# The last linear layer as seven block products, and a repeated weight tile made once and copied

## What was changed

W_one is computed as W_gate and W_up are: its four 256x256 blocks become seven block products with combined weights (S1 to S4, made by VectorE) and combined inputs (T1 to T4 of x after the down product, also made by VectorE), each split into hi and lo. Each block product serves two 128-row halves j and 512 tokens. Partial sums are added into the residual rows by VectorE (`add_one`) as products end. The residual rows' lo parts are made in halves, all of `t_product` runs after the first two block products, and the order and banks of the output pieces are new. All four chunks of W_one load before the residual's second load. Second, the lo part of the short chunk's weights is subtracted for one pair of sequences only, and ScalarE copies it to the other three.

```diff
-        one_at = [2 * SLOT - 2 * H, 2 * SLOT - H, H, 0]
+        one_at = {A11: 2 * SLOT - 2 * H, S1: 2 * SLOT - H, S2: 0, S3: H, S4: 2 * H, A22: 3 * H, A12: 4 * H}
+        one_left_by = {S4: HC, A22: 2 * HC, A12: FC - 1}
...
+        one_of = {A11: one_loaded_block(0, 0), A12: one_loaded_block(1, 0), A22: one_loaded_block(1, 1),
+                  S1: one_loaded_block(0, 1), S2: as_block(b_raw[:, 1, H:2 * H]), S3: one_loaded_block(0, 0),
+                  S4: one_loaded_block(0, 1)}
+        one_order = [A11, S1, S2, S3, S4, A22, A12]
+        x1_hi = [halves(parts[:, 11, :]), parts[:, 8:10, 0:HALF], act_hi[order[0]], act_hi[order[5]]]
+        x1_lo = [halves(parts[:, 15, :]), parts[:, 12:14, 0:HALF], act_lo[order[0]], act_lo[order[5]]]
+        mix_step = {T1: 1, T3: 2, T2: 3, T4: 4}
+        mix1_hi, mix1_lo = [{t: act[order[i]] for t, i in mix_step.items()} for act in (act_hi, act_lo)]
+        mix1 = {T1: halves(w_raw[:, 1, :]), T2: halves(full[:, 5, :]), T3: halves(sums[:, :]), T4: halves(w_raw[:, 1, :])}
...
+        out_pieces = [(0, second_half, one_p3_bank(0)), (1, second_half, one_p3_bank(1)),
+                      (2, second_half, one_p5_bank(0)), (3, second_half, one_p5_bank(1)),
+                      (2, first_half, one_up_bank(0)), (3, first_half, one_up_bank(1)), (0, first_half, one_p2_bank(0)),
+                      (1, slice(0, PAIR), one_p2_bank(1)[:, 0:PAIR]), (1, slice(PAIR, HALF), one_p3_bank(0)[:, 0:PAIR])]
...
+                    for k in range(2, HC):
+                        load_one(k)
...
+                act.wait_ge(short_lo_ready, 3 * g + 1)
+                once = short_lo[:, :, g, 0:1, 0:SHORT].bitcast(F32).broadcast_to((P, HC, PAIRS_OF_SEQS - 1, SHORT))
+                nc.scalar.copy(short_lo[:, :, g, 1:PAIRS_OF_SEQS, 0:SHORT], once).then_inc(short_lo_copied, 1)
...
+                if i == FC - 3:
+                    for k in range(2):
+                        act.wait_ge(one_loaded[k], 16)
+                    hi_of_one(A11)
+                    act.wait_ge(one_sum_ready, 2)
+                    hi_of_one(S1)
...
+            act.wait_ge(one_sum_ready, 3)
+            hi_of_one(S2)
+            hi_of_one(S3)
+            for c in range(2):
                 act.wait_ge(x1_ready, c + 1)
-                if c == HC - 2:
-                    act.wait_ge(first_of_last_done, 1)
-                nc.scalar.copy(x1_hi[c], halves(x_full[:, c, :])).then_inc(x1_hi_ready, 1)
-            hi_of_one(3)
+                for n in range(HALVES):
+                    hi_of_x1(c, n)
+            act.wait_ge(last_step_done, mix_step[T1] + 1)
+            for k in range(2):
+                hi_of_mix1(k + 1, T1, k)
+            act.wait_ge(x1_ready, 3)
+            for n in range(HALVES):
+                hi_of_x1(2, n)
+            act.wait_ge(last_step_done, mix_step[T2] + 1)
+            hi_of_mix1(3, T3, 0)
+            hi_of_mix1(4, T2, 0)
+            act.wait_ge(last_step_done, mix_step[T4] + 1)
+            hi_of_mix1(5, T4, 0)
+            act.wait_ge(one_sum_ready, 4)
+            hi_of_one(S4)
+            act.wait_ge(last_step_done, one_left_by[A22])
+            act.wait_ge(one_loaded[2], 16)
+            act.wait_ge(one_loaded[3], 16)
+            hi_of_one(A22)
+            act.wait_ge(x1_ready, 4)
+            hi_of_x1(HC - 1, 1)
+            hi_of_mix1(6, T2, 1)
+            act.wait_ge(x1_ready, 5)
+            hi_of_x1(HC - 1, 0)
+            hi_of_mix1(7, T3, 1)
+            hi_of_mix1(8, T4, 1)
+            hi_of_one(A12)
...
+                    if i == 0:
+                        out, raw, hi = out[:, :, 0, :], raw[:, :, 0, :], hi[:, :, 0, :]
...
+                    lo_of_one(A11)
+                    dve.wait_ge(one_lo_ready, 1)
+                    one_sum(one_of[S3], one_of[A11], one_loaded_block(0, 1), ALU.subtract)
+                    for k in range(2, HC):
+                        dve.wait_ge(one_loaded[k], 16)
+                    dve.wait_ge(one_sum_ready, 1)
+                    one_sum(one_of[S1], one_loaded_block(0, 1), one_of[A22], ALU.add)
+                    dve.wait_ge(b_down_ready, 1)
+                    one_sum(one_of[S2], one_of[A22], one_of[S3], ALU.subtract)
+                    lo_of_one(S1)
+                    dve.wait_ge(one_lo_ready, 2)
+                    dve.wait_ge(one_sum_ready, 3)
+                    one_sum(one_of[S4], one_of[A12], one_of[S2], ALU.subtract)
...
+            lo_of_one(S2)
+            lo_of_one(S3)
...
             add_x(0)
-            for c in range(1, HC - 1):
-                add_x(c)
-                lo_of_x1(c - 1)
-            lo_of_x1(HC - 2)
-            add_x(HC - 1)
-            lo_of_x1(HC - 1)
-            lo_of_one(3)
-            for s in range(2):
-                dve.wait_ge(t_one_part_ready, s + 1)
-                last = nc.vector.scalar_tensor_tensor(tokens_of(t_one, s), t_one_of(2 + s, s), LORA_SCALE,
-                                                      tokens_of(t_one, s), ALU.mult, ALU.add)
+            add_x(1)
+            dve.wait_ge(down_lo_ready, FC)
+            dve.wait_ge(t_down_lo_ready, 1)
+            dve.wait_ge(x1_ready, 2)
+            for k in range(2):
+                mix1_of(T1, k, x1_half(k, 1), x1_half(k, 0))
+            for c in range(2):
+                for n in range(HALVES):
+                    lo_of_x1(2 * c + n + 1, c, n)
+            add_x(2)
+            dve.wait_ge(x1_ready, 3)
+            mix1_of(T3, 0, x1_half(2, 1), x1_half(0, 1))
+            dve.wait_ge(mix1_ready, 1)
+            mix1_of(T2, 0, x1_half(2, 1), mix1[T1][:, 0])
+            for k in range(2):
+                lo_of_mix1(k + 1, T1, k)
+            dve.wait_ge(mix1_lo_ready, 1)
+            dve.wait_ge(mix1_ready, 4)
+            mix1_of(T4, 0, x1_half(2, 0), mix1[T2][:, 0])
+            for n in range(HALVES):
+                lo_of_x1(n + 5, 2, n)
+            lo_of_mix1(3, T3, 0)
+            lo_of_mix1(4, T2, 0)
+            lo_of_mix1(5, T4, 0)
+            lo_of_one(S4)
+            lo_of_one(A22)
+            add_x(HC - 1, 1)
+            dve.wait_ge(x1_ready, 4)
+            dve.wait_ge(mix1_ready, 2)
+            mix1_of(T2, 1, x1_half(3, 1), mix1[T1][:, 1])
+            add_x(HC - 1, 0)
+            mix1_of(T3, 1, x1_half(3, 1), x1_half(1, 1))
+            dve.wait_ge(x1_ready, 5)
+            dve.wait_ge(mix1_ready, 7)
+            dve.wait_ge(mix1_lo_ready, 2)
+            mix1_of(T4, 1, x1_half(3, 0), mix1[T2][:, 1])
+            lo_of_x1(7, 3, 1)
+            lo_of_x1(8, 3, 0)
+            lo_of_mix1(6, T2, 1)
+            def add_one(o, n, bank, done, j, ready):
+                dve.wait_ge(done, j + 1)
+                nc.vector.tensor_tensor(x1_half(o, n), bank, x1_half(o, n), ALU.add).then_inc(ready, 1)
+            dve.wait_ge(mix1_ready, 8)
+            for j in range(2):
+                add_one(j, 0, one_up_bank(j), one_p1_done, j, one_p1_kept)
+            lo_of_mix1(7, T3, 1)
+            lo_of_mix1(8, T4, 1)
+            for j in range(2):
+                add_one(j, 1, one_p5_bank(j), one_p5_done, j, one_p5_kept)
+            for j in range(2):
+                dve.wait_ge(one_p5_kept, j + 1)
+                add_one(j, 1, one_up_bank(j), one_p6_done, j, one_p6_kept)
+                dve.wait_ge(t_one_part_ready, j + 1)
+                last = nc.vector.scalar_tensor_tensor(tokens_of(t_one, j), t_one_of(2 + j, j), LORA_SCALE,
+                                                      tokens_of(t_one, j), ALU.mult, ALU.add)
             last.then_inc(t_full_ready, 1)
+            lo_of_one(A12)
             lo_of_t(2, t_stack, t_one)
-            for i, (o, tok) in enumerate(out_pieces):
+            for j in range(2):
+                add_one(j + 2, 1, one_up_bank(j), one_p7_done, j, one_p7_kept)
+            for i, (o, tok, bank) in enumerate(out_pieces):
                 dve.wait_ge(out_done, i + 1)
-                nc.vector.tensor_tensor(x_full[:, o, tok], out_bank(i), x_full[:, o, tok], ALU.add).then_inc(out_ready, 1)
+                if i < 2:
+                    dve.wait_ge(one_p6_kept, o + 1)
+                if i in (2, 3):
+                    dve.wait_ge(one_p7_kept, o - 1)
+                if i >= 6:
+                    dve.wait_ge(one_p1_kept, o + 1)
+                nc.vector.tensor_tensor(x_full[:, o, tok], bank, x_full[:, o, tok], ALU.add).then_inc(out_ready, 1)
...
+                        pe.wait_ge(short_lo_copied, g + 1)
...
+                last_rows(i, first=i == 0).then_inc(last_step_done, 1)
             down_short(HC - 1)
-            def one_chunk(k, o):
-                cols = slice(o * P, (o + 1) * P)
-                product(banks(o), (one_hi[k][:, cols], one_lo[k][:, cols]), (x1_hi[k], x1_lo[k]), k == 0)
+            def one_product(out, b, j, v_hi, v_lo, first=False, closes=True):
+                pe.wait_ge(one_lo_ready, one_order.index(b) + 1)
+                for k in range(2):
```

(220 more changed lines are left out.)

## What the kernel has to compute

```python
# base: x @ W.T; each adapter adds B (A x) * 0.5, chosen by the sequence's index
gate = lora_add(x @ W_gate.T, x, A_gate, B_gate)     # 512 -> 1376
up   = lora_add(x @ W_up.T,   x, A_up,   B_up)       # 512 -> 1376
act  = silu(gate) * up
x = x + lora_add(act @ W_down.T, act, A_down, B_down)  # 1376 -> 512
x = x + (x @ W.T + (x @ lora_A[label]) @ lora_B_w.T * 0.5)  # W_one: 512 -> 512
```

## Where the time went without the edit

| what | before |
|---|---|
| time, median of 3 | 231.42 us |
| profiled execution, its own time | 231.2 us |
| its span in the trace | 229.4 us |
| TensorE matmul busy | 224.0 us (98%), 1105 matmuls |
| VectorE busy | 157.6 us (69%) |
| ScalarE busy | 107.7 us (47%) |
| granted TensorE clock | 1.00 |
| waits of TensorE in the view of waits | two, 1.3 us each, both in the start |
| VectorE busy from 170 to 190 us | 18.12 of 20 us |
| VectorE busy from 190 to 220 us | 5.64 of 30 us |

### Profiler output for the unedited kernel

One profiled execution on the slowest core, in us unless ns is written; L12 is line 12 of the kernel. 1 busy time (PEld: TensorE's weight loads), 2 busy tenths in 40 slices (PEclk: granted clock), 3 DMA queues, 4 the chain that ended last, 5 costly groups with the idle time before them and its releaser, 6 DMA issues.

```text
span 229.4 us, 3234 instructions
## 1 busy us (share of the span) xinstructions
PE 224.0 (98%) x1105; PEld 187.0 (81%) x1105; DVE 157.6 (69%) x226; ACT 107.7 (47%) x161; POOL 2.6 (1%) x6
## 2 busy tenths in 40 slices
PE   5999999999999999999999999999999999999995
PEld 1789988878888888887888888888888988888884
DVE  1889899999897989989896875215239990230274
ACT  4676696665465665666654744132253250010320
POOL 1000000000000000000000000000000300000000
PEclk9999999999999999999999999999999999999999
DMA  5983151124423314140305212693610100000027
GB/s 187 398 258 126 53 152 29 41 67 154 130 60 111 104 64 139 30 134 0 93 3 138 81 46 77 191 357 98 184 41 8 46 0 3 0 0 0 3 82 284
DMA packets 15728, 22.77 MB, mean 99 GB/s; under 512 B 2530, under 2 KB 10242, under 8 KB 15714
## 3 DMA queue, kind: packets, MB, share of 16 engines
q1 hardware_dynamic: 15714, 22.59, 30.5%
HBM read 20.48 MB, written 2.10 MB: 98 GB/s over the span
## 4 chain that ended last, share of the span: by engine, by line
PE 96%; DMA 2%; DVE 0%; SPq 0%; issue 0%
PE psum L963 36%; PE psum L1014 34%; PE psum L1003 5%; PE psum L1188 4%; PE psum L1112 4%; PE psum L1027 4%; PE psum L1209 3%; PE psum L1257 2%; DMA w_raw<-w_gate_up 2%; PE psum L973 2%; PE psum L1099 1%; PE psum L982 1%; PE psum L1272 1%; DVE full L954 0%; SPq L326 0%; DVE w_hi L774 0%
## 5 line engine op out<-in xcount | busy, mean ns | idle before, releaser
L1014 PE MATMUL psum<-parts,w_hi 128*128 128x512 f32 x224 | 70.0, 394 | 0.0
L1014 PEld LDWEIGHTS psum<-parts,w_hi 128*128 128x128 f32 x224 | 40.0, 189 | 7.3 <-issue 0.4
L1014 PE MATMUL psum<-parts,w_lo 128*128 128x512 f32 x112 | 43.7, 390 | 0.0
L963 PE MATMUL psum<-parts,w_hi 128*128 128x512 f32 x152 | 40.7, 390 | 0.0
L672 DVE TENSOR_TENSOR w_lo<-w_raw,w_hi 128x512 fp32r<-128x512 f32 (+5 forms) x43 | 21.7, 525 | 21.3 <-ACT w_hi L611 21.1
L963 PEld LDWEIGHTS psum<-parts,w_hi 128*128 128x128 f32 x152 | 28.3, 188 | 5.7
L1014 PEld LDWEIGHTS psum<-parts,w_lo 128*128 128x128 f32 x112 | 21.1, 188 | 4.6
L963 PE MATMUL psum<-early_act,w_hi 128*128 128x512 f32 x88 | 23.7, 391 | 0.0
L963 PE MATMUL psum<-parts,w_lo 128*128 128x512 f32 x76 | 23.4, 390 | 0.0
L672 DVE TENSOR_TENSOR parts<-full,parts 128x1024 fp32r<-128x1024 f32 (+1 forms) x17 | 19.6, 1158 | 3.6 <-ACT parts L496 2.8
L741 DVE TENSOR_TENSOR full<-psum,full 128x512 f32<-128x512 f32 x24 | 16.5, 687 | 5.7 <-ACT full L513 3.3
(11 more groups left out here) (110 smaller groups left out, 299.4 us busy)
## 6 DMA issues: line engine op xcount, KB each, us to landing
w_raw<-w_gate_up SPq DMA_DIRECT2D x10, 512.0 KB, 3.4
full<-x_t SPq DMA_DIRECT2D x8, 512.0 KB, 6.8
b_raw<-b_gate_up SPq DMA_DIRECT2D x72, 48.0 KB, 2.0
w_raw<-w_down SPq DMA_DIRECT2D x11, 256.0 KB, 2.9
out_t<-full SPq DMA_DIRECT2D x7, 256.0 KB, 2.3
w_raw<-w_one SPq DMA_DIRECT2D x4, 256.0 KB, 2.9
b_raw<-b_gate_up SPq DMA_DIRECT2D x8, 96.0 KB, 3.0
sums<-a_gate_up SPq DMA_DIRECT2D x8, 64.0 KB, 4.7
```

The lines of the kernel that those rows point to most:

```text
L963: mm = nc.tensor.matmul(out[:, n, :], w, v[:, n, :], start=first and w is w_h and v is v_h, stop=False)
L1014: mm = nc.tensor.matmul(out, w, v[k], start=first and k == 0 and w is w_h and v is v_hi, stop=closes and k == 1 and w is w_l, skip_group_c ...
```

## On the chip

The edit saved 1.2% of the run time.

The changed kernel takes 228.46 us (median of 5 runs, 228.15 to 229.66) against 231.42 us before: ratio 0.9875, with a 95% interval of 0.9842 to 0.9909. The forecast was 228.8 us. The profiled execution took 228.46 us itself and its span is 226.7 us.

What follows compares the result with a forecast made beforehand. TensorE was taken to bound the kernel from 183.94 us to the last matmul. From 231.42 us, 12 fewer matmuls take off 2.7 us and stalls add about 0.1 us: 228.8 us, range 228.2 to 230.2 us.

Steps and rivals of the forecast that it cites:

- Counting matmuls: W_one on TensorE: 84 matmuls of 512 columns instead of 96, 12 fewer at 0.228 us each, 2.7 us saved.
- the small pieces at the end: End of W_one on TensorE: pieces claimed to stay as many as before, like the adapter products and the last addition.
- The margin of VectorE: From 181.34 us to the down product's end near 199 us: nearly 17 us of VectorE work in 17.7 us, narrowly hidden.
- The work behind it: VectorE after the down product: about 11 us of work in some 12 us until the seventh product needs its first sum.
- The stall term of 0.1 us: Allowance of about 0.1 us for stalls, because VectorE's new work is only narrowly hidden.
- The way to a slower time: VectorE falls behind in the crowded stretch; T2, T3 products and later sums wait, near 231.8 us; chance of slower 0.05.
- the threshold of 3 us: VectorE falling 3 us or more behind in the crowded stretch was to hand back the 2.7 us.
- The copied lo part: Short stage: two VectorE operations of 1.76 us fall to roughly a quarter; TensorE has no gap, so no gain or cost.

## Afterwards

### Why the prediction was right

**The cause.** The kernel is faster because the last linear layer takes 84 matmuls of 512 columns where it took 96 (two of 256 columns counted as one), on an engine that works without a gap. From the end of the down product to the last addition the layer took 27.77 us before and 24.97 us after, 2.80 us of the 2.96 us measured. With one block product computed twice, so that there were 96 matmuls again and all else stayed as changed, the kernel took 231.21 us beside 231.22 us for the kernel before.

**Counting matmuls: right.** The forecast priced 12 matmuls at 0.228 us each, from a run of 18 in the trace of before, and got 2.7 us. Putting 12 back lengthened the first piece of the layer from 5.47 to 8.19 us, by 2.72 us. One detail was off: the forecast kept the small pieces at the end as many, but the new form takes 12 matmuls of 256 columns in place of 24, so that what left is 6 of 512 and 12 of 256 columns. At 0.228 us and 0.120 us (84 in 10.07 us) these are 2.81 us, and 2.80 us were measured. The Trainium skill (TensorE: Matmul & The Clock Gate, "Wait — 56ns, not 53.3ns?") has 215.7 ns from start to start at 512 columns and the full clock; an estimate from that page is 2.6 us for the 12. The trace's 0.228 us is 6% above the page's figure, and the measurement decides.

**The margin of VectorE: too narrow.** The forecast said that, while TensorE finishes the down product, VectorE's 17 us of new and old work barely fit into 17.7 us, and allowed 0.1 us of stalls. There were none: TensorE's waits, 0.5 to 1.3 us, all lie in the start. The stretch took 16.0 us (181.50 to 197.49 us), and 1.72 us of idle time followed. The term that was mis-sized is the 128x512 operation: it was counted at its record's 0.68 us, but four in a row took 2.49 us, one every (2.49 - 0.68) / 3 = 0.60 us. The work behind it was counted too high as well, at about 11 us in 12 us until the seventh product (that with T3) needs its first sum: from 199.20 us to the end of that sum at 210.65 us VectorE worked 9.5 us and was idle for 1.95 us. Adding 2.86 us of idle VectorE work ahead of the last residual addition left the time at 228.41 us and the layer at 24.97 us, so the true room was more than that. With 8.68 us added the layer grew by 4.74 us, which puts the room near 8.68 - 4.74 = 3.9 us (an estimate; a little of that growth, some 0.4 us, is due to TensorE's fallen clock and not to VectorE). The stall term of 0.1 us should have been zero; with it gone and the detail above the sum is 228.6 us, and 228.46 us were measured.

**The way to a slower time: real, but further off.** The forecast named VectorE falling 3 us behind as what would hand the gain back. That mechanism exists: with 8.68 us added TensorE waited 3.15 us for the lo parts of the last residual chunk, and the kernel took 234.58 us. The wait came at the adapters' first product, ahead of the products with the combined inputs T2 and T3 where the forecast looked for it. But 2.86 us more work cost nothing, so the threshold of 3 us, counted from VectorE's state in the changed kernel, was too low.

**The copied lo part: nothing on the path, as forecast.** Subtracting the lo part for one pair of sequences and copying it cut two VectorE operations of 1.76 us to 0.56 us. From the start of the short stage's 84 matmuls to the last addition, the kernel before took 209.22 us, and 209.19 us with the copy alone; the changed kernel without the copy took 206.35 us, and 206.38 us with it. TensorE is fed in that stage either way. In whole times the kernels with the copy were a little slower (231.83 against 231.22 us, and 228.70 against 228.11 us). Only for the first does the interval of the ratio (1.0002 to 1.0043) leave out no difference, and barely. The trace with the copy alone is longer only in the start, before the copy's first instruction, so a cost of the copy of up to half a microsecond is neither shown nor excluded.

### What to carry to other kernels

When one engine runs without a gap to the end, count what leaves it and price each by the pace of a run of them in the trace, not by its record (0.39 us for a matmul that comes every 0.228 us). The same holds for the engine that must make room for the new work: pace, not record length, says whether it fits. Relief for an engine that nobody waits for, as the copied lo part gave, is not a gain.

### What was not expected of the hardware

TensorE stood still for 3.15 us while it waited for VectorE (behind 8.68 us of added work), and the granted clock fell from 1.00 to 0.50, the lower of its two levels, 1.2 GHz; the microsecond in which it fell has a mean of 0.79. It was at 0.50 from 212 to 215 us and back at 1.00 after that; the 44 matmuls behind the wait cost 1.6 us more than in the changed kernel (10.75 against 9.15 us). The Trainium skill (TensorE: Matmul & The Clock Gate, "What's actually happening") says that the default state is the throttled one, and activity releases it; the trace agrees, with 0.50 behind the idle stretch and 1.00 again once TensorE was at work. So this wait of TensorE was not paid by its own length alone, though here most of the 1.6 us covered a second wait.

A VectorE operation of 128x512 that waits for the one just ahead of it came every (2.86 - 0.68) / 3 = 0.73 us, one that doesn't came every 0.60 us, although all of them signal a semaphore. The Trainium skill (VectorE: DVE Perf Modes, "The DRAIN you can't avoid") says that a next operation that is not held starts earlier than the end of the flush behind the one before it. The pace of 0.60 us, below the 0.68 us of a record, agrees with that; the 0.12 us between the two paces is what the waiting cost in these runs.
